# Dense expert stages: gates of experts 1 to 7 spread over the partitions by two DMA transfers instead of by a matmul of TensorE

**Profile.** One profiled execution on the slowest core, in us unless ns is written; L12 is line 12 of the kernel. 1 busy time (PEld: TensorE's weight loads), 2 busy tenths in 40 slices (PEclk: granted clock), 3 DMA queues, 4 the chain that ended last, 5 costly groups with the idle time before them and its releaser, 6 DMA issues.

```text
span 790.7 us, 12062 instructions
## 1 busy us (share of the span) xinstructions
PE 692.5 (88%) x4179; PEld 376.7 (48%) x4179; DVE 464.1 (59%) x766; ACT 287.2 (36%) x519; POOL 273.9 (35%) x228
## 2 busy tenths in 40 slices
PE   8981999899998899985579999999938878999996
PEld 4441888443333433342234444333403436888884
DVE  1114999245546655549989975555476573544552
ACT  1114600025661356527640002566171123454440
POOL 4000475110001411219929961001103405666641
PEclk7995999989999999999989999999879989999999
DMA  8377300100100010002100001011000048777734
GB/s 220 89 138 160 125 1 1 54 0 22 27 20 14 0 28 20 23 10 94 49 2 0 1 28 26 20 27 44 0 0 1 0 127 282 242 236 234 240 116 85
DMA packets 41955, 55.48 MB, mean 70 GB/s; under 512 B 11376, under 2 KB 32496, under 8 KB 41904
## 3 DMA queue, kind: packets, MB, share of 16 engines
q1 hardware_dynamic: 35520, 49.62, 22.2%
q0 software_dynamic: 2496, 3.84, 1.4%
q10 hardware_dynamic: 3888, 1.36, 0.8%
HBM read 46.21 MB, written 13.31 MB: 75 GB/s over the span
## 4 chain that ended last, share of the span: by engine, by line
PE 54%; DVE 26%; issue 6%; DMA 6%; POOL 4%; ACT 2%; ACTq 1%; SPq 0%; DVEq 0%; POOLq 0%
PE psall L926 11%; PE psall L932 11%; PE psall L1161 7%; DVE ARENA L1573 6%; DVE ARENA L1605 4%; PE psall L985 4%; PE psall L1183 4%; PE psall L920 2%; POOL ARENA L662 2%; PE psall L1150 2%; DVE ARENA L1470 2%; POOL RSTD L592 2%; PE psall L885 2%; PE psall L1000 1%; PE psall L871 1%
## 5 line engine op out<-in xcount | busy, mean ns | idle before, releaser
L705 ACT ACTIVATE SQ<-psall 128x512 f32<-128x512 f32 x16 | 9.6, 597 | 191.3 <-PE psall L885 191.3
L719 ACT ACTIVATE GELT<-psall,B 128x512 f32<-128x512 f32 x96 | 58.1, 688 | 33.7 <-PE psall L926 33.6
L1378 DVE SCALAR_TENSOR_TENSOR HWTT<-psall,B,HWTT 128x512 f32<-128x512 f32 x48 | 36.0, 751 | 56.2 <-PE psall L932 55.5
L871 PE MATMUL psall<-CST 128*128 128x512 f32 x136 | 69.0, 653 | 0.0
L926 PE MATMUL psall<-Z,EW 64*128 64x512 f32 x256 | 66.0, 635 | 0.0
L1161 PE MATMUL psall<-ARENA 64*128 64x128 f32 x468 | 62.4, 280 | 2.1 <-DMA ARENA<-w_rows 1.3
L592 POOL TENSOR_TENSOR RSTD<-VEPS,NEGHALF 128x8 f32<-128x8 f32 x16 | 26.0, 1643 | 109.5 <-DVE VEPS L1237 101.0
L1681 DVE TENSOR_TENSOR ARENA<-ARENA,psall 128x512 f32<-128x512 f32 x39 | 26.8, 688 | 60.5 <-ACT ARENA L853 58.7
L1161 PEld LDWEIGHTS psall<-ARENA 64*128 64x128 f32 x468 | 55.0, 187 | 5.0 <-ACT ARENA L836 2.5
L662 POOL TENSOR_TENSOR ARENA<-ARENA 128x1024 f32<-128x1024 f32 x21 | 50.5, 2405 | 18.6 <-DVE ARENA L1605 17.2
L1605 DVE TENSOR_TENSOR ARENA<-ARENA,psall 128x1024 f32<-128x1024 f32 x48 | 54.4, 1206 | 3.8 <-ACT psall L788 3.8
(11 more groups left out here) (253 smaller groups left out, 1323.3 us busy)
## 6 DMA issues: line engine op xcount, KB each, us to landing
ARENA<-w_rows SPq DMA_DIRECT2D x39, 576.0 KB
EW<-in_experts SPq DMA_DIRECT2D x24, 128.5 KB, 2.1
w_rows<-in_swiglu SPq DMA_DIRECT2D x2, 1536.0 KB
z_rows<-ARENA SPq DMA_DIRECT2D x4, 512.0 KB, 5.4
ARENA<-v_scratch SPq DMA_DIRECT2D x32, 55.0 KB
conv_scratch<-ARENA SPq DMA_DIRECT2D x4, 432.0 KB
ARENA<-conv_scratch SPq DMA_DIRECT2D x8, 216.0 KB, 6.9
EW<-in_experts SPq DMA_DIRECT2D x24, 64.0 KB, 1.8
```

Of the source, the lines that this page charges most:

```text
L719: act.activation(GEL[u % 8], PS[u % 4][:], ACT.Gelu, bias=B1[:, bass.ds(i * 8 + (m * 16 + (u // 8) * 2 + chunk), 1)]).then_inc(S["gelu_don ...
L871: nc.tensor.matmul(PS[bank][:], IDENT, CST[:, 0:BLK], start=True, stop=True, skip_group_check=True)
```

**Old kernel.**

| | before |
|---|---|
| median of 3 runs | 789.57 us |
| lowest and highest | 786.25, 791.89 us |
| profiled execution, its own time | 792.51 us |
| its span | 790.7 us |
| mean granted TensorE clock | 0.947 |
| TensorE busy | 692.5 us (88%) |
| VectorE busy | 464.1 us (59%) |
| ScalarE busy | 287.2 us (36%) |
| GpSimd busy | 273.9 us (35%) |

**Reference program.**

```python
# layers 0 and 2 (layer 1 has the experts' own layernorm gain and bias ahead of W1)
z = layernorm(x)                                  # 2048 tokens x 64
gate = top-2 softmax of (z @ Wg + bg)             # 2048 x 8, two of 8 not zero
for e in range(8):
    h = gelu(z @ W1[e] + b1[e])                   # 2048 x 256
    x = x + gate[:, e, None] * (h @ W2[e] + b2[e])
```

**Change tried.** The transposed gates (16 x 1024, plain fp32) are stored to a scratch tensor in DRAM once a stage. For experts 1 to 7 two transfers of 64 partitions each, one for each half of the tokens, read the expert's row of 1024 values back, repeated over the 64 partitions, into one of two buffers (GR). VectorE multiplies with that buffer. Expert 0 keeps a matmul, now plain fp32, and its copy. The high and low split, the cast selectors of GpSimd and its steps for layers 0 and 2 are gone; TensorE's first pair of experts is code of its own ahead of the loop, and so is VectorE's. Four semaphores of stores to scratch are merged into one.

```diff
-        WTS = sb("WTS", [P, COLS], F32R)
+        WTS = sb("WTS", [2 * E, COLS])
...
-        GB = [HWTT[:, (2 + b) * BLK:(3 + b) * BLK] for b in range(NB)]
+        GR = [HWTT[:, 2 * BLK:4 * BLK], XC]
...
                     if m:
-                        sp.wait_ge(S["gy_ready"], 4 * (m * E + e - 1))
+                        sp.wait_ge(S["gy_ready"], 2 * (m * E + e - 1))
                     load_w2(m, e, e)
 
+            def load_gate(e, slot):
+                for hf in range(HALVES):
+                    sp.dma_start(half(GR[slot], hf), g_d[hf, bass.ds(e, 1), :].to_broadcast([C, COLS])).then_inc(
+                        S[f"g_loaded{slot}"], 16)
+
             def rest_experts(m):
+                sp.wait_ge(S["wts_ready"], 2 * m + 2)
+                sp.dma_start(g_d.rearrange("h e x -> (h e) x"), WTS[:]).then_inc(S["scratch_stored"], 16)
+                sp.wait_ge(S["scratch_stored"], (32, 48, 96)[m])
+                load_gate(1, 1)
                 with sp.Fori(0, E // 2 - 1) as i:
                     for e in range(2):
                         sp.wait_ge(S["h_ready"], i * 16 + (64 * m + 8 * (e + 1)))
                         load_w1(m, i * 2 + e + 2, e)
-                        sp.wait_ge(S["gy_ready"], i * 8 + 4 * (m * E + e + 1))
+                        sp.wait_ge(S["gy_ready"], i * 4 + 2 * (m * E + e + 1))
                         load_w2(m, i * 2 + e + 2, e)
+                        sp.wait_ge(S["y_used"], i * 4 + (16 * m + 2 * e + 2 + FREE))
+                        load_gate(i * 2 + e + 2, e)
...
+            def prepare_experts():
+                def pair(i):
                     for e in range(2):
-                        if not (m == 0 and first):
-                            pool.wait_ge(S["gy_ready"], i * 8 + (4 * (m * E + e - 1) - 1))
-                        pool.wait_ge(S[f"w1_loaded{e}"], i * 16 + 16 * (m * E // 2 + 1))
+                        pool.wait_ge(S[f"w1_loaded{e}"], i * 16 + 16 * (E // 2 + 1))
                         pool.sem_inc(S["pool_gate"], 1)
-                        if m == 1:
-                            pool.tensor_scalar(EG[e][:], EW[e][:, 0:HID], EW[e][:, HID:HID + 1], None, ALU.mult).then_inc(
-                                S["pool_step"], 1)
-                            pool.wait_ge(S["pool_step"], i * 2 * steps + (ch.n + e * steps + 1))
-                            pool.sem_inc(S["pool_gate"], 1)
-                        pool.tensor_copy(SELE[e][:], SEL[:, bass.ds(i * 2 * P + e * P, P)]).then_inc(S["w1_ready"], 1)
-
-                pair(0, True)
+                        pool.tensor_scalar(EG[e][:], EW[e][:, 0:HID], EW[e][:, HID:HID + 1], None, ALU.mult).then_inc(
+                            S["w1_ready"], 1)
+
+                pair(0)
                 with pool.Fori(1, E // 2) as i:
-                    pair(i, False)
-                ch.n += E * steps
...
-            def gate_rows(slot, b):
-                nc.tensor.matmul(PS[6 + b][:], SELE[slot][:], blk(WTS, b), start=True, stop=True).then_inc(S["gy_ready"], 1)
+            def gate_rows(b):
+                nc.tensor.matmul(PS[6 + b][:], SEL[0:2 * E, 0:P], blk(WTS, b), start=True, stop=True).then_inc(S["gb_ready"], 1)
...
-                def pair(i, last):
+                def pair(i, first, last):
 
                     for e in range(2):
                         for b in range(NB):
                             end = last and e == 1 and b == 1
                             if b == 1 and not end:
-                                pe.wait_ge(S["w1_ready"], i * 2 + (8 * m + e + 2))
+                                if m == 1:
+                                    pe.wait_ge(S["w1_ready"], i * 2 + (e + 2))
+                                else:
+                                    pe.wait_ge(S[f"w1_loaded{1 - e}"], i * 16 + 16 * (m * E // 2 + 1 + e))
                             for chunk in range(HCH):
                                 pe.wait_ge(S["gelu_done"], i * 16 + (64 * m + 8 * e + 4 * b + 2 * chunk + 2))
                                 if not end:
@@ -949,20 +951,25 @@
                             if b == 0:
                                 pe.wait_ge(S[f"w2_loaded{e}"], i * 16 + 16 * (m * E // 2 + 1))
                             pe.wait_ge(S["y_used"], i * 4 + (16 * m + 2 * e + b + 1))
-                            pe.wait_ge(S["wts_ready"], 2 * m + b + 1)
-                            gate_rows(e, b)
+                            if first and e == 0:
+                                pe.wait_ge(S["wts_ready"], 2 * m + b + 1)
+                                gate_rows(b)
                             project(e, b)
 
 
                 pe.wait_ge(S["z_ready"], 2 * (2 * m + 1) + 2)
-                pe.wait_ge(S["w1_ready"], 8 * m + 1)
+                if m == 1:
+                    pe.wait_ge(S["w1_ready"], 1)
+                else:
+                    pe.wait_ge(S["w1_loaded0"], 16 * (m * E // 2 + 1))
                 hidden(0, 0, 0)
                 hidden(0, 0, 1)
                 idle_turns(2, 7)
                 gates(m)
-                with pe.Fori(0, E // 2 - 1) as i:
-                    pair(i, False)
-                pair(E // 2 - 1, True)
+                pair(0, True, False)
+                with pe.Fori(1, E // 2 - 1) as i:
+                    pair(i, False, False)
+                pair(E // 2 - 1, False, True)
...
             def split_gates(m):
                 for b in range(NB):
                     dve.wait_ge(S["wt_ready"], 2 * m + b + 1)
-                    hi = blk(WTS[0:16], b)
-                    ch.link(dve.tensor_copy(hi, PS[6 + b][0:16, :]))
-                    dve.tensor_tensor(blk(WTS[32:48], b), PS[6 + b][0:16, :], hi.bitcast(F32), ALU.subtract).then_inc(S["wts_ready"], 1)
-
-            def combine(b, steps, count, bias):
-
-                dve.wait_ge(S["gy_ready"], steps - 1)
-                y = YG
+                    dve.tensor_copy(blk(WTS, b), PS[6 + b][0:2 * E, :]).then_inc(S["wts_ready"], 1)
+
+            def combine(slot, b, count, bias):
+                dve.wait_ge(S["gy_ready"], count)
                 dve.sem_inc(S["dve_gate"], 1)
-                dve.tensor_copy(GB[b], PS[6 + b][:]).then_inc(S["gb_ready"], 1)
-                dve.wait_ge(S["gb_ready"], count)
-                dve.wait_ge(S["gy_ready"], steps)
-                dve.sem_inc(S["dve_gate"], 1)
-                dve.scalar_tensor_tensor(y[b], PS[4 + b][:], bias, GB[b], ALU.add, ALU.mult).then_inc(S["y_used"], 1)
+                dve.scalar_tensor_tensor(YG[b], PS[4 + b][:], bias, blk(GR[slot], b), ALU.add, ALU.mult).then_inc(S["y_used"], 1)
                 dve.wait_ge(S["y_used"], count + FREE)
-                dve.tensor_tensor(blk(X, b), blk(X, b), y[b], ALU.add).then_inc(S["x_added"], 1)
+                dve.tensor_tensor(blk(X, b), blk(X, b), YG[b], ALU.add).then_inc(S["x_added"], 1)
                 dve.wait_ge(S["x_added"], count)
 
             def experts(m):
-                with dve.Fori(0, E // 2) as i:
+                def pair(i, first):
                     for e in range(2):
+                        if not (first and e == 0):
+                            dve.wait_ge(S[f"g_loaded{e}"], i * 32 + 32 * ((3 + e) * m + e))
+                            dve.sem_inc(S["dve_gate"], 1)
                         for b in range(NB):
-                            combine(b, i * 8 + 2 * (16 * m + 2 * e + b + 1), i * 4 + (16 * m + 2 * e + b + 1),
-                                    B2[:, bass.ds(i * 2 + (m * E + e), 1)])
+                            if first and e == 0:
+                                dve.wait_ge(S["gb_ready"], 2 * m + b + 1)
+                                ch.link(dve.tensor_copy(blk(GR[0], b), PS[6 + b][:]))
+                            combine(e, b, i * 4 + (16 * m + 2 * e + b + 1), B2[:, bass.ds(i * 2 + (m * E + e), 1)])
+
+                pair(0, True)
+                with dve.Fori(1, E // 2) as i:
+                    pair(i, False)
```

More of the change, by code:

```diff
@@ L173, in program @@
         SEL = sb("SEL", [P, E * P])
-        SELE = [sb(f"SELE{s}", [P, P], F32R) for s in range(2)]
         NEGHALF = sb("NEGHALF", [P, GT])
@@ L366, in program @@
         S = {n: sem(n) for n in """
-            mw_loaded mw_ready kv_clear kv_ready kv_done q_ready q_done v2_stored vw_loaded
-            key_ready sprod_ready psprod_ready sprod_used smx_ready sc_ready att_ready attp_ready asum_ready vprod_ready vprod_used pvprod_ready pvprod_used out2_ready out2_stored out2_loaded0 out2_loaded1
+            mw_loaded mw_ready kv_clear kv_ready kv_done q_ready q_done scratch_stored vw_loaded
+            key_ready sprod_ready psprod_ready sprod_used smx_ready sc_ready att_ready attp_ready asum_ready vprod_ready vprod_used pvprod_ready pvprod_used out2_ready out2_loaded0 out2_loaded1
             wb_loaded bn_ready h2_clear x2_ready x3_ready x2_done x3_done ft_ready dft_ready wa_ready h2_ready inv_ready inv_used inv_added
@@ L377, in program @@
```

(51 more changed lines are left out.)

**After the run.** Change in run time: -1.4%.

The changed kernel takes 778.25 us (median; 776.19 to 779.3), beside 789.42 us for the kernel before in the same comparison: 11.2 us less, a ratio of 0.9859 with a 95% interval of 0.9813 to 0.9906. Repeated beside more runs of the kernel before it took 776.47 us against 787.95 us, a ratio of 0.9865 (0.9826 to 0.9905). A ratio is taken over the fast runs of both sides of a comparison and is not the quotient of the two medians.

What follows compares the result with a forecast made beforehand. TensorE was taken to bound the three dense expert stages. Per stage 6.0 + 0.3 - 0.9 - 0.4 = 5.0 us, 15 us in all, gave 775 us, range 769 to 784, with 0.84 for faster by over 1%.

Steps and rivals of the forecast that it cites:

- The removed matmul and the end of the stage: Dense stages, TensorE: 14 gate matmuls of 0.43 us gone, 6.0 us, plus 0.3 us for VectorE's gate copy in the last block.
- Other copies of VectorE and the casts of GpSimd run in slack: VectorE's copies except the last block's, and GpSimd's work, are off the path; no gain or cost was counted for them.
- Expert 0's plain fp32 matmuls: Expert 0's two gate matmuls a stage become plain fp32 with two records, each 0.43 us dearer: 0.9 us a stage.
- The table load: ScalarE reloads its table once a stage; with blocks of 3.79 us first-layer matmuls wait about 0.4 us for it.
- The transfers stay hidden: Gate loads for experts 1 to 7 land in 2.3 to 5.1 us, with about 11 to 12 us before first use.
- The strongest way to end slower: An expert's two gate loads run serially, 10.2 us against 8.4: about 32 us waiting, kernel about 822 us; slower's chance 0.05.
- 15 us in all, all of it on the path: Sum over the three dense stages, 5.0 us each, expected to come off the kernel's time in full.

**Why the prediction was right, and where it was off.**

The forecast was 775 us in a range of 769 to 784 and faster by over 1% as the likeliest outcome; the kernel took 778.25 us instead of 789.42.

The main cause is TensorE's time. In the dense stages TensorE ran without a gap, one step of 4.21 us after another, and 0.43 us of each was the matmul that spread the gates. Without it a step is 3.79 us, and each of the three stages fell from 68.6 to 63.9 us, 14.3 us in all. With a matmul of the same size put back into the 14 steps of experts 1 to 7 of the changed kernel, its result read by nobody, the stages took 69.5 us and the kernel 793.1 us, 0.4% above the kernel before (788.7 us). With the matmul merely cut from 512 to 64 columns in the kernel before, and everything else left, the kernel took 782.1 us and its stages 65.9 us.

Point by point:

- *The removed matmul and the end of the stage, 6.0 + 0.3 us a stage.* Right: 13 pieces of 0.43 us in the chain and 0.9 us at the end, 6.5 us.
- *Other copies of VectorE and the casts of GpSimd run in slack.* Right inside the stages: with them still dropped and only the matmul back, nothing of the gain was left. Outside them it was not free to drop the casts: GpSimd now runs a memset of 0.95 us earlier, in the layernorm ahead of the third stage, and a copy of VectorE that is on the path there took 1.14 us instead of 0.48, 0.65 us in the chain. The prediction put this at nothing.
- *Expert 0's plain fp32 matmuls, 0.43 us more each.* The direction was right and the size too small: they take 1.05 us of the chain and not 0.86, 0.62 us more than in fp32r, 3.7 us in the kernel. The row that the prediction read, four records in 1.96 us, gives 0.98 us for a matmul and would have been nearer. With fp32r put back for expert 0 the two stages that ran at the full clock took 62.6 us instead of 63.9. The trace has two records for each fp32 matmul of 512 columns and one for fp32r. The Trainium skill, "FP8 and Floating Point Precision", section "TensorE Precision Notes", says that true fp32 takes four passes through the array; the traces show two records and 1.05 us against one record and 0.43 us for fp32r, and no run here shows the passes themselves.
- *The table load, 0.4 us a stage.* Right: 0.42 us by the chain, and 0.42 to 0.44 us a stage came back when ScalarE's loop was written out. Every load lasted 1283 ns. The Trainium skill, "ScalarE: Activation LUTs", section "What ACT_TABLE_LOAD costs", states about 1283 ns for the load, with which the trace agrees, and a drain of about 1380 ns besides, for a switch to a different set. The trace shows no drain as a row of its own: ScalarE had been idle for 1.41 us when the load began at 202.63 us, the load took 1.28 us, and the next GELU started at 203.93 us.
- *The transfers stay hidden.* Right: they landed in 3.8 us (median), and in none of 48 cases did VectorE wait for them. Added to the kernel before, with the matmul in place, they changed its time by a ratio of 1.0004 (0.9968 to 1.004). The strongest way to end slower had the two transfers of an expert one after the other at 5.1 us each; the median landing was 3.8 us after a transfer's own issue, with the second issued 0.6 us behind the first, and an expert has 7.6 us. The Trainium skill, "DMA: Bandwidth & Descriptors", section "Rules for kernel authors", advises to issue a DMA early and to wait on its semaphore late; here the load of expert 1 was issued 10.8 us ahead of its first use, and the fixed time did not show.

The step that was off is the last: "15 us in all, all of it on the path". The stages gave 14.3 us, near the 15, but the medians differ by 11.2 us, and in the repetition by 11.5 us. Part of the missing 3 us lies in the layernorm ahead of the third stage. From its second matmul to the gates' transposes it is 15.57 to 15.58 us in the three profiles of kernels in which GpSimd still casts the selectors, and 16.22 us or more in all five of kernels in which it does not. The common part is the 0.65 us of VectorE's slower copy. That GpSimd's memset beside it is the reason is read from the timing in these eight profiles; no run moved the memset back. In two of the five, the profile of the changed kernel among them, another 1.5 us went with a lower granted clock (0.81 against 0.90 in the kernel before for that profile). Whether the change causes that too is not shown.

The rest was not found. Outside the stages the profile of the kernel before has 584.8 us in all and the two of the changed kernel have 583.8 and 582.5 us, and all eight profiles scatter between 578.4 and 587.9 us. 14.3 us would give a ratio of 0.982, which lies in the interval of the first comparison, 0.9813 to 0.9906, and just outside that of the repetition, 0.9826 to 0.9905. 14.3 less 0.65 us gives 0.9827, which both intervals hold, if barely. The other kernels do not settle it. By the medians they lie 1.7 to 1.8 us above what their stages account for against the kernel before (4.4 us where the stages give 2.6 with the matmul put back, -6.6 for -8.3 with the short matmul, -14.7 for -16.4 with expert 0 in fp32r). By the ratios they are 3.2, -10.3 and -17.5 us, two of them below. Whether more than the 0.65 us is lost outside the stages, or only the clock scatters there, stays open. So 778.25 us fell into the range around 775 us with the cost of expert 0's matmuls put too small and one cost left out.

**What to carry to other kernels.**

Where one engine runs without a gap, read the size of each piece of its step from the chain of waits: a piece that another unit can do, here a broadcast by DMA with 10 us of notice, comes off the time in full, and inside that stretch the work of engines with slack does not. Ask also what an engine with slack does next when its work is gone: here GpSimd's next memset came earlier and a copy on the path beside it took 0.65 us longer. When the step gets shorter, look at what was just covered before (here a table load of 1.28 us inside a loop) and at what the new form costs where the old one is still used (here fp32 instead of fp32r). Judge a gain of 1 or 2% by the stages it acts in, as the rest of a long kernel scatters by as much (here 9.5 us over eight profiles), and then compare the rest stretch by stretch and not as one sum.

**What the runs showed of the hardware.**

- The first 20 us of the two profiles (before and changed) run the same matmuls, and were granted a clock of 0.74 in one (part of the time at 1.2 GHz) and 1.00 (2.4 GHz throughout) in the other; the first two matmuls of the layernorm took 3.19 us in the chain and the same two 2.00 us. By the matmul behind that layernorm (19.48 us in one, 15.71 us in the other) the executions were 3.8 us apart, long before the first dense stage.
- A fp32r matmul of 64 columns held the chain for 0.23 us, where one of 512 columns held it for 0.43 us: an eighth of the columns, but half of the time.
- A fp32 matmul of 512 columns with only 16 rows took 1.05 us of the chain between two other groups. Why it is more than two pieces of 0.43 us was not tried.
- Two transfers that repeat one row of 4 KB over 64 partitions each landed in 3.8 to 3.9 us (256 KB, the medians for the two buffers, 42 transfers in all), with the weight loads behind them at 3.6 instead of 2.1 us.
- A VectorE copy of 128x512 fp32 that began 0.09 us into a GpSimd memset of 0.95 us took 1.14 us, in five profiles of five; beside a GpSimd cast it took 0.48 or 0.49 us, and most of the 16 copies of its line took 0.43 us.
